# Newton–Schulz square roots of 1024 matrices: x given by rows and by columns, constants added behind the products, all engines in a new order

**Profile.** How to read it: one execution, slowest core, us unless ns; L and a number is a source line. 1 busy time by engine, 2 the same in 40 slices (tenths; PEclk the granted TensorE clock), 3 DMA queues, 4 the chain that set the end, 5 groups by cost and what they waited for, 6 DMA issues and landing times.

```text
span 357.4 us, 9450 instructions; the slowest of 8 cores (350.7 to 357.4 us)
## 1 busy us (share of the span) xinstructions
PE 346.1 (97%) x2770; PEld 342.1 (96%) x2770; DVE 258.8 (72%) x644; ACT 207.0 (58%) x476; POOL 171.0 (48%) x142
## 2 busy tenths in 40 slices
PE   6899999999899999999999999999999999999994
PEld 5789999999899999999999999999999999999994
DVE  5779898989978966798759967597678238413816
ACT  1234886859553794738764694659864540864050
POOL 0122540516873776643955558635965534713200
PEclk9559999999998888988889898898888988988999
DMA  6870021111347436633366414433272423130304
GB/s 165 227 198 1 3 54 37 46 47 32 78 116 215 108 88 184 170 97 76 75 185 173 103 48 130 122 95 83 65 189 60 104 56 106 50 87 16 106 0 117
DMA packets 46704, 34.95 MB, mean 98 GB/s; under 512 B 5312, under 2 KB 38080, under 8 KB 46656
## 3 DMA queue, kind: packets, MB, share of 16 engines
q1 hardware_dynamic: 46656, 34.36, 36.6%
HBM read 8.39 MB, written 8.39 MB: 47 GB/s over the span
## 4 chain that ended last, share of the span: by engine, by line
PE 89%; DVE 4%; issue 2%; DMA 2%; POOL 1%; ACT 1%; SPq 0%; DVEq 0%; ACTq 0%; POOLq 0%
PE bank L1344 84%; PE bank L1339 3%; DMA x_sb<-x 2%; DVE x_sb L935 1%; DVE p_t L906 1%; POOL a_n L412 1%; DVE p_n L913 1%; PE bank L1439 1%; SPq L332 0%; PE bank L1330 0%; ACT a_n L524 0%; DVE blocks_a L843 0%; DVE zq_n L923 0%; PE bank L1335 0%; DVE stats L737 0%
## 5 line engine op out<-in xcount | busy, mean ns | idle before, releaser
L425 POOL TENSOR_TENSOR p_n<-blocks_p,eye_pd 32x512 f32<-32x512 f32 x44 | 55.7, 1267 | 46.2 <-DVE blocks_p L843 41.1
L412 POOL TENSOR_TENSOR a_n<-a_n,eye_p 128x512 f32<-128x512 f32 x32 | 40.2, 1272 | 58.9 <-DVE blocks_a L843 36.8
L1344 PE MATMUL bank<-p_n,p_t 128*128 128x128 f32 x512 | 67.2, 292 | 0.1
L1344 PEld LDWEIGHTS bank<-p_n,p_t 128*128 128x128 f32 x512 | 64.8, 208 | 0.5 <-issue 0.4
L412 POOL TENSOR_TENSOR w_n<-w_n,eye_p 128x512 f32<-128x512 f32 x32 | 40.0, 1275 | 35.3 <-PE bank L1339 21.0
L524 ACT ACTIVATE a_n<-x_sb,a_bias,a_scale 128x128 f32<-128x128 f32 x120 | 48.2, 489 | 6.7 <-DVE a_bias L795 6.6
L445 POOL TENSOR_TENSOR x_sb<-x_sb,y_t 128x512 f32<-128x512 f32 x28 | 34.8, 1273 | 20.4 <-ACT y_t L565 20.2
L928 DVE SCALAR_TENSOR_TENSOR p_t<-bank,eye 128x512 f32<-128x512 f32 x32 | 22.0, 690 | 30.0 <-PE bank L1344 29.9
L553 ACT ACTIVATE v_t<-bank 128x512 f32<-128x512 f32 x32 | 19.1, 597 | 37.4 <-PE bank L1344 37.2
L541 ACT ACTIVATE y_t<-bank 128x512 f32<-128x512 f32 x32 | 19.0, 595 | 34.8 <-PE bank L1344 34.2
L906 DVE TENSOR_TENSOR p_t<-bank,eye_pt 128x512 f32<-128x512 f32 x32 | 21.6, 681 | 22.4 <-PE bank L1344 22.3
(11 more groups left out here) (74 smaller groups left out, 600.1 us busy)
## 6 DMA issues: line engine op xcount, KB each, us to landing
x_sb<-x SPq DMA_DIRECT2D x32, 256.0 KB, 5.8
out<-x_sb SPq DMA_DIRECT2D x32, 256.0 KB, 2.9
p_n<-blocks_p SPq DMA_DIRECT2D x112, 64.0 KB, 2.0
a_t<-blocks_a SPq DMA_DIRECT2D x84, 64.0 KB, 2.0
w_t<-blocks_w SPq DMA_DIRECT2D x72, 64.0 KB, 2.0
```

The costliest lines, as they stand in the source:

```text
L412: return nc.gpsimd.tensor_tensor(tile[:, bs(b)], tile[:, bs(b)], on_batch(eye_p1), ALU.add)
L425: return nc.gpsimd.tensor_tensor(dst[rows, i], blocks_p[rows, i], eyes, ALU.add)
L1344: ins = nc.tensor.matmul(into[:, i], lhs_t(m), rhs(m), start=True, stop=True)
```

**Starting point.**

| what | before |
| --- | --- |
| timed, median of 3 runs | 338.59 us (338.38 to 339.56) |
| span of the profiled execution, slowest core | 357.4 us |
| spans of the 8 cores | 350.7 to 357.4 us |
| TensorE busy | 346.1 us (97%) |
| VectorE / ScalarE / GpSimd busy | 258.8 / 207.0 / 171.0 us |
| DMA: HBM read and written | 8.39 and 8.39 MB |
| packets on the DMA queues | 46704, 34.95 MB in all |
| median granted clock of TensorE, die 0 / die 1 | 0.929 / 0.914 |

**Reference program.**

```python
def _L0_conv_ref(A):                       # NUM_ITER = 5
    A2 = A.reshape(b_s * c, n_c, n_c)
    normA = jnp.sqrt(jnp.sum(A2 * A2, axis=(1, 2)))
    Y = A2 / normA[:, None, None]
    I = jnp.eye(n_c, dtype=A.dtype)[None]
    Z = jnp.broadcast_to(I, A2.shape)
    for _ in range(NUM_ITER):
        T = 0.5 * (3.0 * I - jnp.matmul(Z, Y))
        Y = jnp.matmul(Y, T)
        Z = jnp.matmul(T, Z)
    sA = Y * jnp.sqrt(normA)[:, None, None]
    return sA.reshape(b_s, c, n_c, n_c)

def _gn(v, G=16, eps=1e-5):                # group of 2 channels: mean and variance
    g = v.reshape(B_, G, C_ // G, H_, W_)
    m = jnp.mean(g, axis=(2, 3, 4), keepdims=True)
    s = jnp.var(g, axis=(2, 3, 4), keepdims=True)
    return ((g - m) / jnp.sqrt(s + eps)).reshape(v.shape)

x = x + _L0_conv_ref(_gn(x))               # x: (32, 32, 128, 128) float32
```

**Patch.**

- The host hands the core x twice: by rows (partition i holds row i of all 16 matrices of a step, 2 KB for a batch) and by columns, `x_t`. From step 1 on A transposed is made by ScalarE from `x_t` with the same scale and bias as A. In step 0 TensorE transposes x, not A, and ScalarE scales the bank. The block transposes, block moves and block copies of A are gone.
- P1·A is no longer put into A by an addition of P1·I before `aa`; VectorE adds P1·A to the product as it evicts the bank. The constants of the quartic are put into A (and W) by GpSimd behind `aa` (and `ww`). W is held scaled by 1/P1.
- W of step 1 and P2 of step 1 are transposed by blocks and DMAs, not by TensorE.
- Z and Q have a buffer each, and T5 takes Q's.
- One `bn_stats` takes the two matrices of a group; the output scales are made for two steps at a time.
- The order of all engines is written out, in pairs of product kinds one batch apart, and the bank of each product is given in the table of turns. The start has 15 warming transposes instead of 42.

```diff
-        BY_PE = dict(a={0}, p={0, 1}, w={0, 1}, p2={0, 1, last})
+        BY_PE = dict(p={0, 1}, w={0}, p2={0, 7})
...
-            def load(s):
-                for b in range(BATCHES):
-                    sp.dma_start(x_sb[:, s % SLOTS, bs(b)], x_dram[s, :, bs(b)]).then_inc(x_loaded[s % SLOTS][b], 16)
+            def load(s, b):
+                if s >= SLOTS and b == 0:
+                    sp.wait_ge(out_stored[s % SLOTS], 16 * BATCHES * (s // SLOTS))
+                sp.dma_start(x_sb[:, s % SLOTS, bs(b)], x[s, :, bs(b)]).then_inc(x_loaded[s % SLOTS][b], 16)
+
+            def load_t(s, b):
+                if s >= 2:
+                    sp.wait_ge(y2_ps, done(s - 2, b))
+                sp.dma_start(a_t[s % 2][:, bs(b)], x_t[s, :, bs(b)]).then_inc(xt_loaded[s % 2][b], 16)
...
-            def a_plus_p1(s, b):
-                pool.wait_ge(*((at_ps, pe_transposes_of("a", s, b)) if by_pe("a", s) else (a_blocks, blocks_of("a", s, b))))
-                add_p1(a_n[s % 2], b).then_inc(a_p1_ready, 1)
+            def a_shift(s, b):
+                pool.wait_ge(aa_ps, done(s, b))
+                shift(a_n[s % 2], b, eye_shift).then_inc(a_shifted, 1)
...
+            def make_a_t(s, b):
+                act.wait_ge(*small_at(chain_of(s, b), BIAS_MADE))
+                if s == 0:
+                    act.wait_ge(xt_ps, done(0, b))
+                else:
+                    act.wait_ge(xt_loaded[s % 2][b], 16 * len(range(2 - s % 2, s + 1, 2)))
+                for i, m in enumerate(mm(b)):
+                    src = bank_of("xt", 0, b)[:, i] if s == 0 else a_t[s % 2][:, m]
+                    ins = nc.scalar.activation(a_t[s % 2][:, m], src, ACT.Identity,
+                                               scale=a_scale[:, s % 2, m:m + 1], bias=a_bias[:, s % 2, m:m + 1])
+                ins.then_inc(at_ready, 1)
...
             def p_from_banks(s, b):
                 dve.wait_ge(aa_ps, done(s, b))
                 if s >= 1:
                     dve.wait_ge(pp1_ps, done(s - 1, b))
-                nc.vector.tensor_tensor(p_t[:, bs(b)], bank_of("aa", s, b)[:], on_batch(eye_pt), ALU.add).then_inc(p1_ready, 1)
+                nc.vector.scalar_tensor_tensor(p_t[:, bs(b)], a_t[s % 2][:, bs(b)], P1, bank_of("aa", s, b)[:], ALU.mult, ALU.add).then_inc(pt_ready, 1)
...
+            def xt(s, b):
+                into = claim("xt", s, b)
+                pe.wait_ge(x_loaded[0][b], 16)
+                transposes(into, b, lambda m: x_sb[:, 0, m], xt_ps)
+
             def aa(s, b):
                 into = claim("aa", s, b)
-                if by_pe("a", s):
-                    pe.wait_ge(at_ready, pe_transposes_of("a", s, b))
-                elif b == 0:
-                    pe.wait_ge(a_copied, squares_of("a", s, len(DIAGONAL)))
-                    pe.wait_ge(at_moved, squares_of("a", s, len(OFF_DIAGONAL) * MOVES))
-                pe.wait_ge(a_p1_ready, done(s, b))
-                products(into, b, lambda m: a_n[s % 2][:, m], lambda m: t_of(a_t[s % 2], m), aa_ps)
+                pe.wait_ge(*an_done(s, b))
+                pe.wait_ge(at_ready, done(s, b))
+                products(into, b, lambda m: a_n[s % 2][:, m], lambda m: a_t[s % 2][:, m], aa_ps)
...
-            keep_warm(16)
+            keep_warm(10)
+            xt(0, 0)
             mean_product(0)
-            keep_warm(5)
+            xt(0, 1)
             mean_product(1)
-            keep_warm(5)
             sq_product(0)
-            keep_warm(8)
+            for b in range(2, 4):
+                xt(0, b)
             sq_product(1)
             mean_product(2)
-            keep_warm(8)
-            at(0, 0)
+            keep_warm(5)
+            aa(0, 0)
             sq_product(2)
-            aa(0, 0)
-            at(0, 1)
             pn(0, 0)
             aa(0, 1)
```

In the middle steps TensorE goes from four batches of one kind at a time to this (step 3 of the new table, an extract):

```diff
-                for b in every:
-                    pp2(i, b)
-                for b in every:
-                    v(i, b)
-                for b in every:
-                    y4(i, b)
+            pp2(3, 2)
+            v(3, 0)
+            pp2(3, 3)
+            v(3, 1)
+            mean_product(8)
+            v(3, 2)
+            y4(3, 0)
+            v(3, 3)
+            y4(3, 1)
```

More of the change, by code:

```diff
@@ L396, in _ @@
-            for b in every:
-                store(last - 1, b)
-            for b in every:
-                store(last, b)
+            for b in range(3):
+                store(1, b)
+            move_p2(2)
+            for b in range(4):
+                load_t(5, b)
+            store(1, 3)
+            load(6, 0)
+            move_w(3)
+            move_p(4)
+            for b in range(1, 4):
+                load(6, b)
+            for b in range(2):
+                store(2, b)
+            load_t(6, 0)
@@ new lines, in _ @@
+            store(2, 2)
+            move_p2(3)
+            store(2, 3)
+            for b in range(1, 4):
+                load_t(6, b)
+            load(7, 0)
+            move_w(4)
+            move_p(5)
+            for b in range(1, 4):
+                load(7, b)
+            for b in range(3):
+                store(3, b)
+            move_p2(4)
+            for b in range(4):
+                load_t(7, b)
+            store(3, 3)
+            move_w(5)
+            move_p(6)
+            for b in range(3):
+                store(4, b)
@@ new lines, in _ @@
+            for k in range(4):
+                p_square(4, k)
+            for b in range(2):
+                x_plus_y5(2, b)
+            w_shift(3, 0)
+            x_plus_y5(2, 2)
+            w_shift(3, 1)
+            x_plus_y5(2, 3)
+            for b in range(2, 4):
+                w_shift(3, b)
+            w_shift_over(3, 3)
+            for k in range(4):
+                p2_square(3, k)
+            for b in range(4):
+                a_shift(5, b)
+            a_shift_over(5, 3)
+            for k in range(4):
+                p_square(5, k)
@@ new lines, in _ @@
+            for b in range(2):
+                x_plus_y5(3, b)
+            w_shift(4, 0)
+            x_plus_y5(3, 2)
+            w_shift(4, 1)
+            x_plus_y5(3, 3)
+            for b in range(2, 4):
+                w_shift(4, b)
+            w_shift_over(4, 3)
+            for k in range(4):
+                p2_square(4, k)
+            for b in range(4):
+                a_shift(6, b)
+            a_shift_over(6, 3)
+            for k in range(4):
+                p_square(6, k)
+            for b in range(2):
+                x_plus_y5(4, b)
@@ new lines, in _ @@
+            w_shift(5, 0)
+            x_plus_y5(4, 2)
+            w_shift(5, 1)
+            x_plus_y5(4, 3)
+            for b in range(2, 4):
+                w_shift(5, b)
+            w_shift_over(5, 3)
+            for k in range(4):
+                p2_square(5, k)
+            for b in range(4):
+                a_shift(7, b)
+            a_shift_over(7, 3)
+            for k in range(4):
+                p_square(7, k)
+            w_shift(6, 0)
+            x_plus_y5(5, 0)
+            w_shift(6, 1)
@@ L503, in _ @@
+            x_plus_y5(5, 1)
+            w_shift(6, 2)
+            x_plus_y5(5, 2)
+            w_shift(6, 3)
+            x_plus_y5(5, 3)
+            x_plus_y5_over(5, 3)
+            for k in range(4):
+                p2_square(6, k)
+            for b in range(2):
+                w_shift(7, b)
+            x_plus_y5(6, 0)
+            w_shift(7, 2)
+            x_plus_y5(6, 1)
+            w_shift(7, 3)
+            for b in range(2, 4):
+                x_plus_y5(6, b)
         @block.scalar
@@ new lines, in _ @@
+            w_square(2, 2)
+            make_a_t(4, 3)
+            y4_copy(1, 0)
+            v_copy(1, 2)
+            w_square(2, 3)
+            y4_copy(1, 1)
+            v_copy(1, 3)
+            y4_copy(1, 2)
+            for k in range(2):
+                fourth_roots(1, k)
+            roots(7)
+            y4_copy(1, 3)
+            y5_scaled(1, 0)
+            for k in range(2):
+                fourth_roots(2, k)
+            for b in range(1, 4):
+                y5_scaled(1, b)
+            for b in range(2):
+                make_a_n(5, b)
@@ new lines, in _ @@
+            p2_beside(2, 0)
+            y2_copy(3, 0)
+            p2_beside(2, 1)
+            make_a_n(5, 2)
+            y2_copy(3, 1)
+            w_copy(3, 0)
+            p2_beside(2, 2)
+            y2_copy(3, 2)
+            p2_beside(2, 3)
+            w_copy(3, 1)
+            make_a_n(5, 3)
+            y2_copy(3, 3)
+            w_copy(3, 2)
+            for b in range(2):
+                make_a_t(5, b)
+            w_copy(3, 3)
+            for b in range(2, 4):
+                make_a_t(5, b)
@@ new lines, in _ @@
+            y4_copy(2, 0)
+            for k in range(3):
+                w_square(3, k)
+            y4_copy(2, 1)
+            w_square(3, 3)
+            y4_copy(2, 2)
+            v_copy(2, 0)
+            y4_copy(2, 3)
+            for b in range(1, 4):
+                v_copy(2, b)
```

(285 more changed lines are left out.)

1984 lines of the change are left out of this document (989 added, 995 removed), and 75 rows, old and new, of tables (W4_SCALE, order).

**Forecast.** TensorE was taken as the bound from 20 us on. Savings of 11.7 us of profiled span, 11.1 timed, less about 1 us of new waits, gave net 10 us: 328.5 us, range 321.5 to 336.

**Effect.** New time over old: 1.0618, so slower.

The changed kernel took 361.55 us (median of 6 runs, 357.47 to 377.8) against 339.06 us (338.38 to 339.56) of the kernel before beside it: ratio 1.0618, 95% interval 1.0567 to 1.0669. It is 6% slower. In two of the six executions, of 367.82 and 377.8 us, cores stood at a lower clock; the ratio leaves these two out.

The account below looks back on a forecast made before the run.

Parts of the forecast that it names:

- The start saves about 7 us.: Start: step 0 transposes 3.8 us, waits for additions 2.0, fewer warming transposes 0.7, x landing in longer pieces 0.5.
- GpSimd's additions: Start: two additions that products waited for now run behind them; 2.0 of 2.6 us counted, given four scaled ScalarE copies.
- x landed later, not sooner: Start: a landing of x in longer pieces may give 0.5 us, called a guess.
- 32 transposes out of TensorE's stream, 4.7 us.: Step 1: 16 transposes of W and 16 of P2 leave TensorE, 2.3 and 2.4 us, together 4.7.
- About 1 us of new waits.: Against the gains: dependent products two batches apart, VectorE's new order, W and P2 through DMA queues; about 1 us.
- off the path: Middle stretch: TensorE busy 40.00 of 40.00 us, so dropped copies and shifts of other engines cannot shorten the kernel.
- ScalarE gains work but stays under TensorE.: Steady stretch: ScalarE's busy time rises but stays below TensorE's; no separate cost given.
- The way to end slower: lower clock at the start and 1 us of waits a step, 342 us.: Fewer warming transposes keep TensorE's clock low, 6 us at the start, plus eviction waits every step: 14 us, giving 342.
- The timed run is 0.95 of the profiled one.: Whole kernel: the 11.7 us saved of the profiled span were scaled by 0.95 to 11.1 us timed.

Follow-up runs that it names:

- the kernel with the early statistics: The changed kernel with the statistics of steps 5 to 7 reading the x of step 4: 362.67 us beside 338.68 us, ratio 1.0717.

**Why the prediction was wrong.**

The prediction was 328.5 us (321.5 to 336) with 0.84 for faster; measured were 361.55 us, 22.5 us more than before.

**The main cause** is new waits of TensorE for engines whose work now stands in another fixed order: it idled 34.6 us in the slowest core, against 14.2 us before. The largest part is late x. VectorE meets the statistics of steps 5 to 7 before x is reloaded, with evictions behind them that TensorE needs. It idled 13.7 us for x there (4.52, 3.06 and 6.16 us; in the kernel before nothing after the first 17 us), and TensorE 13.4 us in turn (4.11, 2.06, 2.19 and 5.05 us). Eleven shorter waits after 100 us, most of them for evictions by VectorE and ScalarE, make another 9.7 us, where the kernel before idles 1.4 us. Behind the long gaps TensorE ran at the lower of its two clock levels, where a batch of 1.06 us takes 1.9 to 2.0: roughly another 8 us.

Why x is late differs by step. In step 5 its load was issued at 105.93 us, earlier than in the kernel before (110.10), but VectorE came to the statistics at 107.3 us and not at 115.5; with the columns of x left out from step 4 on the load went out at 102.55 us and no statistic of step 5 waited. In steps 6 and 7 three of the four loads stand behind 24 block moves of 0.6 us in the one DMA queue; the kernel before issues all four ahead of them (for step 7 at 182.5 us, not 209.9).

Shown by: the eight cores, whose spans (344.9 to 360.0 us) follow their waits for x in these steps (5.7 to 13.7 us) in order but for one pair; the loads put ahead of the moves, which took the gap of 5.05 us away, though that kernel took 366.6 us, with 30 of 48 cores at a clock of 0.81 for 160 us; and the statistics made independent of the late x, which on a die with a nearly full clock brought the slowest core from 356.3 to 349.9 us, with the kernel before at 344.5. That is about half of the loss there, and 3.6 of 9.4 us as a mean over the cores of that die. The shorter waits are read from the trace; of them only ScalarE's copies were tried.

Point by point:

- *The start saves about 7 us.* Right in kind, too large in size: the first product starts at 13.76 us instead of 17.32 in the slowest cores, and at 14.1 instead of 15.9 us as a mean of the eight. Start and transposes together were to give 11.7 us; at 100 us the new kernel is 6 us of products ahead in the slowest core and 4 us on average, no more than the transposes alone were to give. Part of what was summed was not there: TensorE idled 1.7 us for GpSimd's additions, where 2.0 us were counted, and x landed later, not sooner (VectorE's first wait for it 2.2 to 4.1 us, before 1.3 to 1.8).
- *32 transposes out of TensorE's stream, 4.7 us.* They are out, and 4.4 us are left over in the sum of the two spans. That fits, but it is a rest of rough terms; no run measured the transposes alone.
- *About 1 us of new waits.* This is the step that failed. TensorE's idle time measured 20.4 us more, and the lower clock behind it roughly 8. I had read the busy sums of VectorE, ScalarE and GpSimd (all under TensorE's) as proof that they are off the path. Sums say nothing of an engine that keeps its order: VectorE had 35 us less to do and held TensorE up all the same, since one instruction without its data blocks those behind it. The order of the queues stood in the new code, with the statistics between two evictions of `q_n` and three of four loads behind 24 moves, and I read only the numbers in front of it.
- *ScalarE gains work but stays under TensorE.* True as a sum (237 us), but its copies stand before evictions too. One scaled copy in place of four for A transposed gave 1.6 us on the die with the nearly full clock.
- *The way to end slower: lower clock at the start and 1 us of waits a step, 342 us.* The kind was right, place and size were wrong: the clock at the start was full from 24 us on in the slowest core, and fell behind the gaps at 113, 216 and 269 us; and the time was 361.55 us.
- *The timed run is 0.95 of the profiled one.* Wrong reading: the profiled execution of the kernel before was longer since its clock was 0.86 to 0.90 for most of the time from 100 us on. Profiled again at full clock it spans 336.0 us for 338.6 timed. The scaling changed the sum by 0.6 us only, but it hid that the clock is a quantity of its own in this kernel.

How far this goes: for the runs in which the prediction was measured the cause rests on the two traces and the order of the cores; the remedy gave time back on another chip only. Taking the waits away does not by itself give the time back. With the statistics read from another step the kernel took 362.7 us on a chip where the kernel before took 338.7 at a clock of 0.97 or more: the clock fell to 0.81 for 160 us in 30 of 32 cores. The two that kept it took 345.2 and 349.8 us, the changed kernel 351.9 on average in cores that kept it, and the kernel before 331 to 338: most of the loss stayed. What draws the clock down is open; ScalarE's copies and the order of the products were not tried where it mattered.

**What to carry to other kernels.**

Before an order of work is judged by busy sums, walk each in-order queue and ask of every instruction whether its data can be there: here a wait of VectorE of 6.2 us for a load behind cheap moves cost the bottleneck engine 5 us, and then the clock. Put work whose data comes from far (statistics of a reloaded tile) behind the evictions that the bottleneck waits for, and issue its load ahead of everything that can wait; the first was not tried here, the second took its gap away. Where TensorE is busy for 95% of a long kernel on all cores, read the granted clock of every core before two times are compared, and compare on one chip and one die.

**What was not expected of the hardware.**

- The kernel before, unchanged, took 338.7, 362.1 and 377.8 us (medians) on three chips, by granted clocks of 0.97 to 1.00 (but for one execution of 21), of 0.89 to 0.96 by die, and of 0.84 to 0.91.
- Beside the two levels 1.00 and 0.5 of 2.4 GHz the traces have a third, 0.81. On the first chip it came once in a run, in most cores of the variants of the changed kernel, and lasted 160 to 164 us (TensorE busy 159.77 of 160 us in it); on the third chip it came from 90 us on, in stretches of 15 us on die 0 and shorter ones on die 1, with TensorE 96% busy in the 20 us before the first.
- In the kernel with the early statistics cores 0 and 1, 2 and 3, 4 and 5, 6 and 7 went down within a fraction of a microsecond of each other (129.9 and 130.1, 130.9 and 131.1, 131.5 and 131.7, 132.9 and 133.1 us), each by its own core's clock of time from its first instruction.
